# First norms in groups of four tiles, attention of tiles 0 to 3 ahead of the rest, and 16-bit one-hot operands

**Profile.** One profiled execution on the slowest core, in us unless ns is written; L12 is line 12 of the kernel. 1 busy time (PEld: TensorE's weight loads), 2 busy tenths in 40 slices (PEclk: granted clock), 3 DMA queues, 4 the chain that ended last, 5 costly groups with the idle time before them and its releaser, 6 DMA issues.

```text
span 180.1 us, 2795 instructions
## 1 busy us (share of the span) xinstructions
PE 145.8 (81%) x924; PEld 102.0 (57%) x924; DVE 111.4 (62%) x396; ACT 62.4 (35%) x167; POOL 55.3 (31%) x77
## 2 busy tenths in 40 slices
PE   0388679999998999979989979725975999879970
PEld 0135435976465775857654448504863887558850
DVE  2599955648855687998888642106652666232695
ACT  3357778403536535572573201102202223100000
POOL 8239300899000000000000177760174444710000
PEclk9999999999999999999999999985999699999997
DMA  4999999999999720001011043531022001139952
GB/s 134 329 367 422 422 389 349 348 349 349 348 349 348 240 98 2 0 9 57 0 49 55 4 96 102 131 98 33 4 63 73 16 32 54 58 95 409 410 187 87
DMA packets 21808, 31.34 MB, mean 174 GB/s; under 512 B 2032, under 2 KB 17942, under 8 KB 21794
## 3 DMA queue, kind: packets, MB, share of 16 engines
q1 hardware_dynamic: 20354, 27.71, 44.7%
q0 software_dynamic: 1440, 3.45, 7.1%
HBM read 23.65 MB, written 8.26 MB: 177 GB/s over the span
## 4 chain that ended last, share of the span: by engine, by line
PE 34%; DVE 33%; issue 9%; another core or an unknown queue 8%; ACT 7%; DMA 5%; SPq 1%; POOL 0%; DVEq 0%; POOLq 0%; ACTq 0%
PE bank L1083 8%; PE bank L1376 6%; PE bank L1432 4%; DVE base L1063 3%; PE bank L1398 3%; DMA xin<-in_L_attn_x_dram 3%; PE bank L1213 3%; DVE st L709 3%; DVE bmax L798 2%; DMA arena<-token_rows,gather_idx 2%; DVE rows L819 2%; DVE base L1066 2%; PE bank L1358 2%; PE bank L1389 2%
## 5 line engine op out<-in xcount | busy, mean ns | idle before, releaser
L446 POOL DMA_INDIRECT arena<-token_rows,gather_idx x16 | 16.3, 1019 | 62.2 <-DVE gather_idx L918 57.6
L1376 PE MATMUL bank<-w_sb,arena 128*64 128x128 f32 x256 | 20.0, 295 | 2.0 <-issue 2.0
L1376 PEld LDWEIGHTS bank<-w_sb,arena 128*64 128x64 f32 x256 | 16.1, 148 | 6.1 <-issue 5.2
L455 POOL DMA_INDIRECT results<-arena,res_idx x12 | 11.9, 995 | 18.3 <-DVE arena L1024 15.4
L1213 PE MATMUL bank<-arena 128*128 128x256 f32 x72 | 16.9, 380 | 0.0
L1213 PEld LDWEIGHTS bank<-arena 128*128 128x128 f32 x72 | 13.3, 190 | 2.8 <-issue 1.0
L1083 PE MATMUL bank<-w_sb,h2T 128*128 128x512 f32 x12 | 7.5, 760 | 8.2 <-DMA w_sb<-in_L_wmod_dram 8.2
L1013 DVE TENSOR_TENSOR h2T<-h2T,bank 128x256 f32<-128x256 f32 x8 | 3.4, 421 | 17.2 <-ACT h2T L675 15.9
L539 ACT ACTIVATE prob<-bank,nmax 128x512 f32<-128x512 f32 (+3 forms) x12 | 6.9, 581 | 12.4 <-DVE nmax L802 12.4
L1398 PE MATMUL bank<-w_sb,prob 128*64 128x256 f32 x64 | 9.2, 413 | 1.3 <-issue 1.3
L558 ACT ACTIVATE h2T<-bank,modc 128x128 f32<-128x128 f32 x16 | 6.5, 456 | 11.0 <-PE bank L1221 11.0
(11 more groups left out here) (157 smaller groups left out, 311.0 us busy)
## 6 DMA issues: line engine op xcount, KB each, us to landing
w_sb<-in_L_ffn_w_dram SPq DMA_DIRECT2D x12, 1024.0 KB, 12.1
results<-prob SPq DMA_DIRECT2D x1, 4096.0 KB, 16.7
w_sb<-results SPq DMA_DIRECT2D x7, 512.0 KB, 6.2
token_rows<-rows SPq DMA_DIRECT2D x8, 144.0 KB
xin<-in_L_attn_x_dram SPq DMA_DIRECT2D x4, 256.0 KB, 4.2
w_sb<-in_L_wmod_dram SPq DMA_DIRECT2D x1, 1024.0 KB, 9.1
out_dram<-base SPq DMA_DIRECT2D x8, 128.0 KB, 1.7
w_sb<-in_L_attn_qkv_dram SPq DMA_DIRECT2D x1, 768.0 KB, 6.7
```

Source lines behind the costliest of these rows:

```text
L446: nc.gpsimd.indirect_dma_start(out=slot_in[:, r, :], out_offset=None, in_=rows_d, in_offset=bass.IndirectOffsetOnAxis(ap=gather_idx[:, r:r ...
L455: nc.gpsimd.indirect_dma_start(out=results_d, out_offset=bass.IndirectOffsetOnAxis(ap=res_idx[:, r:r + 1], axis=0), in_=ob[g % 4][:, (r % ...
L1376: last = t.matmul(bank[4 + g % 2][CAP * side:CAP * side + CAP, o:o + F], slotT[:, k, CAP * e:CAP * e + CAP], w[:, e, k, :], start=(k == 0) ...
```

**Starting point.**

| what | before |
|---|---|
| median of 3 runs | 184.0 us (181.98 to 185.3) |
| the profiled execution: its time / its span | 181.81 us / 180.1 us |
| granted TensorE clock, mean | 0.966 |
| PE busy | 145.8 us (81%) |
| DVE busy | 111.4 us (62%) |
| ACT busy | 62.4 us (35%) |
| POOL busy | 55.3 us (31%) |
| chain that ended last, by engine | PE 34%, DVE 33%, issue 9%, unknown 8%, ACT 7%, DMA 5% |

**Reference program.**

```python
sa, ca, ga, sb, cb, gb = split(silu(c) @ wmod)        # each (256,); ga, gb kept at least 0.25 from zero
h = layernorm(x) * (1 + ca) + sa
x_norm = layernorm(h) * gamma + beta
q, k, v = x_norm @ qkv
attn = softmax(causal(q @ k.T / 16)) @ v @ o_proj + h
x = x + ga * attn
h = layernorm(x) * (1 + cb) + sb
scores = sigmoid(h @ gate_w.T)                        # top 2 of 4 groups, then top 4 experts
y = experts(h, top4)                                  # 64 slots per expert, filled in token order
out = x + gb * (y + shared(h))
```

**Change tried.** Seven things change. (1) The moments and reciprocal roots of h go in two groups of four tiles instead of four groups of two; h of tiles 0 to 3 is made first, by DVE alone and straight from PSUM (GpSimd made part of it), and its normed tiles are written half by ACT and half by DVE. (2) q, v and the scores of tiles 0 to 3 come ahead of the norms, turns and projections of tiles 4 to 7, which move into the loop over tiles. (3) PE runs 30 matmuls of 128 columns whose result nobody reads ahead of its first product. (4) `names`, `enum`, `pk` and `slot_no` become 16-bit, and in every one-hot the rank k is now the innermost index. (5) The position sums over tiles before a batch are made once for the whole batch. (6) The seventh tile's sum (`add_attention(6)`) comes ahead of `route_scores(1)`, and the parts of the routing are split and reordered; the copy of the early slots goes from DVE to ACT. (7) The shared expert's products are cut in quarters, which are spread between other matmuls.

```diff
-        RSQRT = [(0, 0, 4), (0, 4, 4)] + [(1, 2 * j, 2) for j in range(NB)] + [(2, i, 1) for i in range(NT)]
+        RSQRT = [(0, 0, 4), (1, 0, 4), (0, 4, 4), (1, 4, 4)] + [(2, i, 1) for i in range(NT)]
+        WARM = 30
...
-        enum = sb("enum", [P, E])
+        enum = sb("enum", [P, E, TOPK], F16)
-        pk = sb("pk", [P, TB, TOPK])
-        hot = sb("hot", [P, NT, TOPK, E], F16)
+        pk = sb("pk", [P, TB, TOPK], F16)
+        hot = sb("hot", [P, NT, E, TOPK], F16)
-        names = sb("names", [P, TB, TOPK])
+        names = sb("names", [P, TB, TOPK], F16)
...
+            def make_h(first, count):
+
                 dve.wait_ge(mod_mm, 1)
+                tiles = range(first, first + count)
+                for i in tiles:
+                    dve.wait_ge(xhat_done, i + 1)
+                    step(v.scalar_tensor_tensor(out=h[:, i, :], in0=bank[0][:, H:2 * H], scalar=1.0, in1=h[:, i, :],
+                                                op0=ALU.add, op1=ALU.mult))
+                settle()
+                for i in tiles:
+                    v.tensor_tensor(h[:, i, :], h[:, i, :], bank[0][:, 0:H], ALU.add).then_inc(h_dve, 1)
+                dve.wait_ge(h_dve, first + count)
...
-                shape = [P, n, TOPK, E]
-                v.tensor_tensor(hot[:, first:first + n], enum[:, :].unsqueeze(1).unsqueeze(1).to_broadcast(shape),
-                                names[:, 0:n, :].unsqueeze(3).to_broadcast(shape), ALU.is_equal).then_inc(hot_done, 1)
+                shape = [P, n, E, TOPK]
+                v.tensor_tensor(hot[:, first:first + n], enum[:, :, :].unsqueeze(1).to_broadcast(shape),
+                                names[:, 0:n, :].unsqueeze(2).to_broadcast(shape), ALU.is_equal).then_inc(hot_done, 1)
...
             x_moments(0)
             shift(0, xstat_done)
-            x_moments(1)
-            mod01_evac()
-            shift(1, xstat_done)
-            make_h(0)
-            make_h(1)
-            shift(2, hstat_done)
+            make_h(0, 4)
+            moments(1, h)
+            shift(1, hstat_done)
+            hn_tile(1)
+            hn_tile(3)
+            x_moments(2)
+            xn1_evac()
+            shift(2, xstat_done)
+            make_h(4, 4)
+            q_evac(0)
+            gates(0)
+            wvo_evac()
+            moments(3, h)
+            row_max(0)
+            mod_columns()
+            row_max(1)
             shift(3, hstat_done)
-            make_h(2)
-            make_h(3)
...
-                if i + 2 < NT:
+                if i < 2 or 4 <= i < 6:
                     row_max(i + 2)
+                elif i == 3:
+                    row_max(4)
                 add_attention(i)
+                if i == 4:
+                    route_choose(0)
+                if i == 5:
+                    place_products(0)
+                if i == 6:
+                    route_scores(1)
+                    route_choose(1)
+                    route_names(1)
                 if i == NT - 1:
-                    route_hot(1)
-                if i == 5:
-                    route_place(0)
-                if i == 1:
+                    route_mask(1)
+                norm_x2(i)
+                if i == 2:
                     q_evac(1)
-                norm_x2(i)
...
+            pe.wait_ge(consts, 5)
+            keep_warm(WARM)
             pe.wait_ge(silu_c_done, 1)
...
+            fold_qk()
             pe.wait_ge(wmod_loaded[1], 16)
             mod_rows(1)
-            fold_qk()
+            turn_h(0)
+            turn_h(1)
             fold_vo()
-            turn_h(0)
+            project_q(0)
             mod_rows(2)
-            turn_h(1)
-            project_q(0)
             turn_gate()
-            turn_h(2)
             scores(0)
             scores(1)
             mod_by_partition()
-            turn_h(3)
             project_v(0)
             project_v(1)
             for i in range(NT):
                 turn_p(i)
                 if i in (4, 6):
                     logits(i // 2 - 2)
-                if i < 2:
-                    project_v(2 + i)
-                if i + 2 < NT:
+                if i in (2, 3):
+                    project_v(i)
+                if i < 2 or 4 <= i < 6:
                     scores(i + 2)
+                elif i == 3:
+                    scores(4)
+                if i == 1:
+                    turn_h(2)
+                    turn_h(3)
                 if i == NT - 1:
                     break
-                if 3 <= i < 6:
+                if i in (4, 5):
                     turn_x(i - 1)
                 weigh_v(i, 0, i + 1)
-                if i == 1:
+                if i == 2:
                     project_q(1)
                 if i == 5:
                     positions(0)
-                if i in (1, 2, 6):
+                if i in (1, 2, 3, 6):
                     turn_x(i - 1)
...
+                if i == 3:
+                    scores(5)
```

More of the change, by code:

```diff
@@ L238, in adaln_attention_moe @@
         seed_done = sem("seed_done")
-        hn_done = sem("hn_done")
+        hn_act = sem("hn_act")
+        hn_dve = sem("hn_dve")
+        hn1_mm = sem("hn1_mm")
+        hn1_done = sem("hn1_done")
         rbase_h = sem("rbase_h")
@@ L309, in adaln_attention_moe @@
         bmax = sb("bmax", [P, NT, 2])
-        RSQRT = [(0, 0, 4), (0, 4, 4)] + [(1, 2 * j, 2) for j in range(NB)] + [(2, i, 1) for i in range(NT)]
+        RSQRT = [(0, 0, 4), (1, 0, 4), (0, 4, 4), (1, 4, 4)] + [(2, i, 1) for i in range(NT)]
         MOMENTS = (mv1, mv2, mv3)
-        scaled_by_pool = lambda i: sum(1 for tile in range(i + 1) if tile % 4)
+        WARM = 30
+        VO_BANK = [bank[b] for b in (6, 7, 7, 7)]
         pos_bank = lambda b: bank[(0, 3, 7)[b]]
@@ L412, in _ @@
             pool.wait_ge(consts, 12)
-            g.tensor_copy(enum[:, :], iota_i[:, 0:E]).then_inc(consts, 1)
+            g.tensor_copy(enum[:, :, :], iota_i[:, 0:E].unsqueeze(2).to_broadcast([P, E, TOPK])).then_inc(consts, 1)
             g.tensor_copy(count_f[:, :], iota_i[:, 32:32 + P]).then_inc(consts, 1)
             g.tensor_copy(token_no[:, :], iota_i[:, 160:160 + NT]).then_inc(consts, 1)
-            pool.wait_ge(mod01, 1)
+            pool.wait_ge(gagb_done, 1)
             for i in range(NT):
[L419 to L431, removed]
+                if i == 1:
+                    pool.wait_ge(hn_dve, 4)
+                pool.wait_ge(h_dve, i + 1)
                 g.tensor_tensor(base[:, i, :], h[:, i, :], mod[:, 2, :], ALU.mult).then_inc(rbase_h, 1)
@@ L568, in gate_exp, with early_slots @@
                              scale=-1.0).then_inc(gexp_done, 1)
+            def early_slots():
+                act.wait_ge(token_mm, 1)
+                a.copy(slot_early[:, :], bank[7][:, SLOTS[0]:SLOTS[0] + 2 * PAIRS]).then_inc(early_read, 1)
             def hot_values(b):
@@ L576, in hot_values @@
                 for k in range(TOPK):
-                    last = a.activation(hot_val[:, 1, first:first + n, k, :], hot[:, first:first + n, k, :], ACT.Copy,
+                    last = a.activation(hot_val[:, 1, first:first + n, :, k], hot[:, first:first + n, :, k], ACT.Copy,
                                         scale=float(k))
@@ L584, in _ @@
                 xhat_tile(i)
+            wT_evac(0)
+            wT_evac(1)
+            wT_evac(2)
             rsqrt_seed(1)
-            wT_evac(0)
+            hn_tile(0)
+            hn_tile(2)
+            act.wait_ge(wqk_mm, 1)
+            a.copy(wqk, bank[3][:, :].rearrange("p (k n) -> p k n", k=KT)).then_inc(wqk_done, 1)
+            act.wait_ge(small_loaded, 64)
+            xn_evac(0)
+            rsqrt_seed(2)
             for i in range(4, NT):
                 xhat_tile(i)
[L589 to L601, removed]
             mod_evac(0)
-            hn_tile(4)
-            hn_tile(5)
+            q_evac(0)
             mod_evac(1)
-            q_evac(0)
             act.wait_ge(ring_filled, ring["gateT"] + 1)
@@ L609, in _ @@
              .then_inc(ring_drained, 1)
+            rsqrt_seed(3)
+            exp_tile(0)
+            exp_tile(1)
+            hn_tile(4)
             hn_tile(6)
-            hn_tile(7)
+            p_evac(0, 0)
+            exp_tile(2)
+            p_evac(1, 0)
+            rsqrt_seed(4)
             xn_evac(2)
             xn_evac(3)
[L614 to L617, removed]
+            exp_tile(3)
+            h2_evac(0)
+            p_evac(2, 0)
+            rsqrt_seed(5)
+            rsqrt_seed(6)
+            q_evac(1)
+            h2_evac(1)
+            p_evac(3, 0)
+            exp_tile(4)
+            h2_evac(2)
+            rsqrt_seed(7)
+            exp_tile(5)
+            p_evac(4, 0)
+            p_evac(4, 1)
+            for i in range(4, NT):
                 if i in (4, 6):
                     gate_exp(i // 2 - 2)
-                if i >= 3:
-                    h2_evac(i - 1)
+                h2_evac(i - 1)
                 if i + 2 < NT - 1:
                     exp_tile(i + 2)
```

(104 more changed lines are left out.)

162 lines of the change are left out of this document (81 added, 81 removed).

**Effect.** Run time went down by 4.7%.

The changed kernel takes 176.89 us in the median of ten runs (173.29 to 182.03), the kernel before 183.03 us (180.81 to 186.02). The ratio is 0.9533, with a 95% interval of 0.9444 to 0.9621: faster by 8.5 us of 183.03. By the medians alone it is 6.1 us. The ratio rests on the two shortest runs, 174.07 and 173.29 us, and leaves the other eight out as slow ones by their times, though the granted clocks of the two groups overlap (0.969 and 0.974 against 0.958 to 0.979). The profiled execution of the changed kernel took 176.71 us (span 174.9 us), near its median; that of the kernel before took 181.81 us, 1.2 us less than its median.

What follows compares the result with a forecast made beforehand. PE had 81% of the span on one chain up to the gather index, so gaps at the front were what could be won. Front 2.5 us, middle 1, tail 1.5: sum 5 us, 184 to 179 us, range 174.5 to 183.5.

Steps and rivals of the forecast that it cites:

- The front: Start of the kernel: normed tiles reach PE near 17 us and the first q near 21, about 4 us earlier.
- Part is given back: Norms, transposes and projections of tiles 4 to 7, now between attention steps, cost some of the 4 us; 2.5 kept.
- slower side: Late norms of tiles 4-7 delay fifth tile's scores: 184.5 us, 186 with longer expert gaps; slower by over 2%: 0.06.
- Middle: Around the sixth tile's norm: one product and slot write move behind, seventh tile's sum no longer awaits routing scores; 1 us.
- tail: Before the gather index: slot one-hot 0.4 us, name one-hot 0.2, position sums 0.3, early slots and first-batch writes 0.6; 1.5 us.
- two products: Two products of 0.56 us each on the chain ahead of the sixth tile's norm; one moves behind it.
- The experts shift as a block: Experts start when the gather index is written, at 101.6 us before, and shift together with it; no separate size given.

**Why the prediction was right in its direction and short in its size.**

The main cause of the gain is that PE gets its work 4.3 us earlier and then has almost no gap up to the gather index. The first normed tiles reached PE at 17.12 us instead of 21.38; from there to the index it took 79.59 us instead of 80.23, PE busy 78.18 us of it instead of 75.23; the index came at 96.71 us instead of 101.61. Up to the index PE is busy for 86.3 us in both traces, without the 30 matmuls that nobody reads, so these 4.9 us are idle time of PE that is gone. Behind the index nothing changed (78.2 us to the end instead of 78.5).

Runs show that this sum holds: in five traces with the second part of the change (16-bit one-hots, reordered routing, shared products in quarters) the stretch from the first turn of h to the index took 79.51 to 79.59 us, whether the turn began at 16.37, 17.12, 18.50 or, on the old front, 21.61 us; with the old front and the old routing it took 80.23 and 80.22 us. So with the second part in place the length is fixed and the start decides. An early start alone is not enough: with the new front (norms in fours, attention of tiles 0 to 3 first, matmuls ahead of the first product) but the old one-hots, routing and whole shared products the turn began at 16.67 us, the stretch took 82.67 us, and the index came only 2.27 us earlier.

Point by point:

- **The front, foreseen as 4 us earlier.** Right: 4.26 at the first turn of h, and 5.35 at the first q. Of the 4.26 us, 0.82 are the first product, which ended at 10.10 us instead of 10.92. The other 3.44 are the way from its end to the turn: 7.02 us instead of 10.46, and so in every trace (7.02 to 7.04 us in six with the new front, 10.46 to 10.48 in three with the old). How the 3.44 us divide between norms in fours, h straight from PSUM by DVE alone and a write shared by ACT and DVE, no run shows.
- **"Part is given back", 1.5 of the 4 us.** This is the step that failed. The prediction kept 2.5 of the 4 us, since the late norms, turns and projections of tiles 4 to 7 would stand ahead of the copy of q and the row maxima. At the fifth tile's row maximum the changed kernel was indeed only 1.23 us ahead, the way that the prediction feared for its slower side. But with the whole change the lead was back at 3.25 us two tiles later, and at the index it was 4.90: in the sum nothing of the 4.26 us was given back. With the new front alone 2.44 of its 4.71 us were lost, and the 2.27 that arrived are close to the 2.5 kept, but not for the reason given: 1.0 us was gone by the seventh tile's row maximum, 1.4 went behind it, in the routing and the last batch, where for some 11 us the granted clock was 0.84.
- **Middle, 1 us, and tail, 1.5 us.** Sized by the durations of single DVE steps, which do not tell what the second part is worth: on the old front it shortened the stretch from the first turn of h to the index by 0.71 us, on the new front by 3.08 (79.59 instead of 82.67). The slot one-hot did fall from 0.97 to 0.56 us. The Trainium skill, "VectorE: DVE Perf Modes", section "Mode 2×_1P — pack two bf16 into one 32-bit read", says why: two 16-bit values share one read if all operands are 16-bit and lie side by side. The trace agrees, and the product with positions in PSUM, which reads 32-bit numbers, stayed at 0.55 us. But nothing of the slot one-hot's gain reached the index: the same layout made the matmuls that map the slots, which stand between the one-hot and the index, longer, 0.94 us instead of 0.56, and from the start of the slot one-hot to the index it took 1.60 us instead of 1.61. The order of the seventh tile's sum and the routing scores was worth nothing either: with the old order put back the stretch took 79.54 us. (Of the "two products" ahead of the sixth tile's norm one is the sum over the other; it did move behind the norm.)
- **What the second part is for was missed.** With the new front alone the index came only 2.27 us earlier, with the second part alone 0.48, with both 4.90. Half of what the second part gives on the new front, 1.56 of the 3.08 us, is the quarters of the shared products, which the prediction left out: with whole products put back the stretch took 81.15 us, nearly all of the loss between the eighth tile's sum and the index (16.0 us instead of 14.49), at a granted clock of 0.83 instead of 1.00 in the first 10 us of that way. Why the clock fell there is not shown; in the kernel before, with whole products too, it stayed at 1.00. The kernel took 178.82 us so, and 176.74 on the same chip with the quarters and 36 matmuls ahead of the first product. The other 1.52 us are not divided among the one-hots, the split of the routing and the position sums.
- **The experts shift as a block.** So it was in the two profiled executions (58.2 and 57.9 us from the index to the first of the last sums). But nine traces show 57.92 to 61.53 us for this way, with a granted clock of 0.86 to 0.94. A sum from one trace can't be surer than that.
- **The time.** The two profiled executions differ by 5.1 us, and 5 were forecast. That is luck. By place, the front was put 1.8 us too low, since nothing of it was given back, and the stretch behind it, 0.64 us shorter instead of 2.5, 1.9 us too high. By parts, the front alone brought 2.27 us and the second part on top of it 2.63, near the 2.5 and 2.5 of the sum, but the front lost its share elsewhere than forecast, and about half of the second part is the quarters, which the sum left out. The median of ten runs, 176.89 us, lay in the range of 174.5 to 183.5 us; by the ratio it is 0.9533 x 183.03 = 174.48 us, just under its lower edge, and 8.5 us faster is well over the 5 forecast. Of these 8.5 us the traces show 4.9 ahead of the index. With 36 matmuls instead of 30 ahead of the first product, else the same kernel, the gain was 5.9 us (ratio 0.9681, 0.9601 to 0.9761) with the index 5.1 us earlier. The two shortest runs, 173.29 and 174.07 us, on which the ratio rests, left no trace. A first product of 1.96 us instead of 2.85 would give 0.9 of the 3.4 and 2.6 us by which they lie below the profiled execution; the rest is seen in no trace, and the way behind the index of the profiled execution, 57.92 us, is already the shortest of nine. So 5.1 us of the gain are explained, and what lies beyond stays open.
- **The slower side.** Its figure of 184.5 us does not follow from its terms: with 4 us won at the front, 6 lost and 2.5 won behind, 184 becomes 183.5 us. Nothing hangs on it, since the fifth tile's scores held up nothing that lasted.

**What to carry to other kernels.**

Where the engine on the chain is busy nearly all the time, look for the moment at which it can first start and for its gaps, and price a reordering by these, not by adding up the durations of steps on other engines. A lead at one step in the middle of such a stretch says little; follow it to the step that all the rest waits for. Two parts of a change need not add up: here one alone brought 2.27 us, the other 0.48, both 4.90. Filler work that an in-order engine has anyway is worth cutting small, so that it fits into the short waits between the steps on the chain. And a layout that speeds up one step must be priced at every step that reads it: here the next step on the chain lost what the first had won.

**What the runs showed of the hardware.**

The first product on PE took 3.66 to 3.75 us where PE had done nothing before it, and 1.95 to 1.96 us where matmuls had run ahead of it; but the same 30 matmuls also gave 2.85 and 2.99 us, and once 3.75. The granted clock in the profile's rows is 1.00, the 2.4 GHz level, in this stretch whether the product took 3.66, 2.85 or 1.96 us, so these records do not show why. The Trainium skill, "TensorE: Matmul & The Clock Gate", Part 1, says that the clock is low until activity releases it and that the moment varies from run to run. The durations would fit that, the clock in the rows does not, so the cause is not shown here.

The rank as innermost index is not free elsewhere: the write of the values on ACT takes 445 ns instead of 265 for 96 elements (three tiles), and the matmuls that map slots, with operands at a stride of four, 237 ns instead of 184. The first lay beside the chain. The second is on it: the slot map ahead of the index took 0.56 us in the three traces with the old layout and 0.93 to 0.95 in the six with the new, as much more as the slot one-hot had become shorter.
